# Delta layer: another assignment of heads to the quarters of TensorE for the answers, and a projection by column halves

## The edit

The 64x64 products of the answers from the state (`answer_state`) write output half j^h instead of half h; those of the answers from the chunk (`answer_new`) write the same halves, so for j = 1 the two heads of a pair stand in exchanged halves of OT. `project` makes one product for each batch j, 128 rows by 64 columns of weights into the output half j, and for j = 1 takes `wout_t`, a second copy of Wout in which the two heads of each pair have changed places. That copy is loaded at the start, in two transfers, and N_WEIGHTS counts them. The handover buffers hold one W2 instead of two when the experts start; the second is loaded when they start.

```diff
--- before.py
+++ after.py
@@ -163,7 +163,8 @@
         NK, NXC, NBETA = 3, 4, 4
         cst = hand.cst
         wk, wq, wv = (hand.w1[:, u] for u in range(3))
-        wout = sb("wout", [P, HP, D])
+
+        wout, wout_t = (sb(n, [P, HP, D]) for n in ("wout", "wout_t"))
         wbeta = sb("wbeta", [P, KD, H])
         bbeta = sb("bbeta", [P, H])
         x_ln = sb("x_ln", [P, 2, D])
@@ -249,7 +250,7 @@
         nc.all_engine_barrier()
 
         ident = cst[:, C_ID:C_ID + P]
-        N_WEIGHTS = 7
+        N_WEIGHTS = 9
         ALL_WEIGHTS = 16 * N_WEIGHTS
         COLUMNS = 2 * (SUB - 1)
         PIECES = sum(-(-(t.shape[0] // P) // EMPTY) for t in emptied)
@@ -309,6 +310,9 @@
             sp.dma_start(wq, Wq.rearrange("(k p) n -> p k n", p=P)).then_inc(weights, 16)
             sp.dma_start(wv, Wv.rearrange("(k p) n -> p k n", p=P)).then_inc(weights, 16)
             sp.dma_start(wout[:], Wout.rearrange("(a p) n -> p a n", p=P)).then_inc(weights, 16)
+            by_head = Wout.rearrange("(a h p) n -> h p a n", h=2, p=DH)
+            for h in range(2):
+                sp.dma_start(wout_t[HALF[h]], by_head[1 - h]).then_inc(weights, 16)
             sp.dma_start(cst[:, C_TRI:], consts[:, C_TRI:]).then_inc(gate_in, 16)
             sp.dma_start(wr[:], Wr.rearrange("(k p) n -> p k n", p=P)).then_inc(gate_in, 16)
 
@@ -372,9 +376,8 @@
                     sp.wait_ge(v_ps, NB)
                     for u in range(3):
                         sp.dma_start(hand.w1[:, u], W1[u].rearrange("(k p) f -> p k f", p=P)).then_inc(hand.w_in[u], 16)
-                        if u < 2:
-                            sp.dma_start(hand.w2[u][:].rearrange("p (f d) -> p f d", d=D),
-                                         W2[u].rearrange("(f p) d -> p f d", p=P)).then_inc(hand.w_in[u], 16)
+                    sp.dma_start(hand.w2[0][:].rearrange("p (f d) -> p f d", d=D),
+                                 W2[0].rearrange("(f p) d -> p f d", p=P)).then_inc(hand.w_in[0], 16)
 
             steps([(blocks_out, 1), (tokens, -2), (residual_rows, 2), (blocks_in, 1), (store, GATE),
                    (inverses_out, 1), (inverses_in, 1), (expert_weights, 2)])
@@ -863,7 +866,7 @@
                 since(pe, n_ok, b)
                 u = place(b)[0]
                 pe.wait_ge(q_ok, upto(b + 3))
-                tiles(lambda h, j, a: banks(d_ps)[HALF[h], j, a], lambda h, j, a: N[HALF[h], 2 * u + j, a],
+                tiles(lambda h, j, a: banks(d_ps)[HALF[j ^ h], j, a], lambda h, j, a: N[HALF[h], 2 * u + j, a],
                       lambda h, j, a: KQ[HALF[h], b % NK, a, j, 1], start=[0], stop=[])
 
             def new_state(b):
@@ -874,7 +877,7 @@
             def answer_new(b):
                 pe.wait_ge(p_ok, b + 1)
                 pe.wait_ge(u_ok, b + 1)
-                tiles(lambda h, j, a: banks(d_ps)[HALF[h], j, a], lambda h, j, a: U[HALF[j], h, a],
+                tiles(lambda h, j, a: banks(d_ps)[HALF[j ^ h], j, a], lambda h, j, a: U[HALF[j], h, a],
                       lambda h, j, a: PT[HALF[j], b % 2, h, a], start=[], stop=[HP - 1]).then_inc(o_ps, 1)
 
             def project(b):
@@ -882,8 +885,9 @@
                 since(pe, r_ok, upto(b + 2))
                 since(pe, w_ok, b)
                 for a in range(HP):
-                    last = pe.matmul(rest[:, 0, 0:D], OT[:, a].rearrange("p j t -> p (j t)"), wout[:, a],
-                                     start=(a == 0), stop=(a == HP - 1))
+                    for j in range(2):
+                        last = pe.matmul(rest[HALF[j], 0, 0:D], OT[:, a, j], (wout_t if j else wout)[:, a],
+                                         start=(a == 0), stop=(a == HP - 1))
                 last.then_inc(w_ps, 1)
 
             def m_turn(b):
@@ -1799,7 +1803,7 @@
     cap0, cap1 = int(1.25 * B * S / E_N), 160
     slots0, slots1 = scratch("slots0", [E_N * cap0, ROW]), scratch("slots1", [E_N * cap1, ROW])
     with ExitStack() as ctx:
-        hand = Handover(nc, ctx, "m0", cap0, slots0, C_PAIR, 2, 3 * HP * 2 * 2 * C)
+        hand = Handover(nc, ctx, "m0", cap0, slots0, C_PAIR, 1, 3 * HP * 2 * 2 * C)
         delta_layer(nc, consts, x, Wq, Wk, Wv, Wbeta, b_beta, Wout, (slots0, slots1), Wr, W1, W2, cap0, slots0, x2, hand)
         experts(nc, "m0", W1, None, W2, None, cap0, x2, hand)
         clear(nc, hand.held)
```

## The computation

```python
def step(W, inp):                                   # W: one 64x64 state for each batch and head
    q_t, k_t, v_t, b_t = inp
    pred = jnp.einsum('bhij,bhj->bhi', W, k_t)
    err = v_t - pred
    W_new = W + b_t[..., None, None] * jnp.einsum('bhi,bhj->bhij', err, k_t)
    o_t = jnp.einsum('bhij,bhj->bhi', W_new, q_t)
    return (W_new, o_t)
_, O = lax.scan(step, W0, xs)
out = jnp.moveaxis(O, 0, 1).reshape(B, T, H * D)
return out @ Wout

x = x + _L0_attn_ref(_layernorm(x), Wq, Wk, Wv, Wbeta, b_beta, Wout)
x = x + _L0_ffn_ref(_layernorm(x), Wr, W1, W2)      # 8 experts, top 1
x = x + _L1_attn_ref(_layernorm(x), ...)            # softmax attention
x = x + _L1_ffn_ref(_layernorm(x), ...)             # 8 experts, top 1
```

## Where the time went without the edit

| what | value |
|---|---|
| time, median of 3 (lowest to highest) | 3066.88 us (3065.01 to 3070.02) |
| the profiled execution: its time, its span | 3065.18 us, 3063.4 us |
| mean granted TensorE clock | 0.978 |
| TensorE matmul busy, whole span | 2868.0 us (94%) |
| VectorE, ScalarE, GpSimd busy | 1668.3, 1162.8, 467.9 us |
| TensorE busy in 500 to 800 us (delta layer's loop) | 281.61 of 300 us |
| VectorE busy in the same stretch | 198.82 us |
| DMA in the first 40 us | 11.83 MB, mean 296 GB/s, around 400 GB/s from 10 us on |

### Its profile

The page is one execution under the profiler, slowest core; times in us unless marked ns, Lnnn a source line. Parts: engine busy times, 40 slices in busy tenths (PEclk is TensorE's granted clock), DMA queues, the critical chain, the costliest instruction groups (busy, mean ns, idle before and its releaser), DMA issues. The chain is left out here.

```text
span 3063.4 us, 75789 instructions
## 1 busy us (share of the span) xinstructions
PE 2868.0 (94%) x32180; PEld 1824.6 (60%) x32180; DVE 1668.3 (54%) x3906; ACT 1162.8 (38%) x2019; POOL 467.9 (15%) x331
## 2 busy tenths in 40 slices
PE   5999999999999769996999999999999999999979
PEld 3777777777777547775444455444545445454556
DVE  3666666676767412222666546666466654656531
ACT  2333333333333100012555535555355553555321
POOL 1232333334343221111000000000000100001011
PEclk9999999999999979998999999999999999999979
DMA  6232323223232322204000001000010000000133
GB/s 184 43 63 47 60 48 57 53 49 70 57 68 45 103 98 93 93 15 117 1 1 1 1 1 42 1 8 6 1 42 1 6 1 20 9 1 1 69 97 103
DMA packets 354929, 135.78 MB, mean 44 GB/s; under 512 B 284491, under 2 KB 342710, under 8 KB 354594
## 3 DMA queue, kind: packets, MB, share of 16 engines
q1 hardware_dynamic: 335714, 98.85, 14.4%
q10 hardware_dynamic: 13120, 20.97, 2.1%
q0 software_dynamic: 5760, 11.12, 1.1%
HBM read 79.58 MB, written 55.28 MB: 44 GB/s over the span
## 5 line engine op out<-in xcount | busy, mean ns | idle before, releaser
L1340 ACT ACTIVATE at_E<-at_ring,at_ntop 128x1024 f32<-128x1024 f32 x512 | 570.4, 1114 | 723.2 <-DVE at_ntop L1439 723.0
L1439 DVE TENSOR_REDUCE at_ntop<-at_ring 128x1 f32<-128x1024 f32 x512 | 603.2, 1220 | 246.4 <-PE at_ring L1720 246.4
L1720 PE MATMUL at_ring<-m_rows,at_K 64*128 64x512 f32 x2048 | 510.2, 616 | 3.0 <-ACT at_E L1340 2.6
L1757 PE MATMUL at_mix<-at_E,at_Vs 128*64 128x512 f32 x2048 | 495.9, 605 | 0.0
L1720 PEld LDWEIGHTS at_ring<-m_rows,at_K 64*128 64x128 f32 x2048 | 176.6, 186 | 330.9 <-issue 167.3
L1676 PEld LDWEIGHTS at_ring<-m_w,m_w 128*128 128x128 f32 x1016 | 174.4, 191 | 203.9 <-issue 189.7
L1676 PE MATMUL at_ring<-m_w,m_w 128*128 128x256 f32 x1016 | 288.6, 408 | 0.6 <-ACT m_w L1322 0.6
L1757 PEld LDWEIGHTS at_mix<-at_E,at_Vs 128*64 128x64 f32 x2048 | 124.2, 136 | 181.2 <-issue 156.8
L603 DVE TENSOR_TENSOR dl_part<-dl_TB,dl_blk 128x1 f32<-128x1 f32 (+14 forms) x480 | 146.0, 304 | 150.6 <-DMA dl_blk<-dl_g_blocks 140.6
L1103 PE MATMUL m_bank<-m_w,m_hid 128*128 128x256 f32 (+1 forms) x896 | 198.4, 380 | 0.7 <-DVE m_hid L1043 0.7
L1446 DVE RECIPROCAL at_rsum<-at_esum 128x2 f32<-128x2 f32 x256 | 42.2, 165 | 272.5 <-ACT at_E L1340 268.1
(11 more groups left out here) (212 smaller groups left out, 3921.8 us busy)
## 6 DMA issues: line engine op xcount, KB each, us to landing
dl_g_blocks<-dl_G SPq DMA_DIRECT2D x64, 256.0 KB, 4.2
m_w<-L_ffn_W ACTq DMA_DIRECT2D x10, 1024.0 KB, 6.4
m_w<-L_ffn_w ACTq DMA_DIRECT2D x10, 1024.0 KB, 6.4
dl_t_blocks<-dl_TB SPq DMA_DIRECT2D x32, 256.0 KB, 2.2
slots<-dl_empty SPq DMA_DIRECT2D x25, 260.0 KB, 9.1
m_w<-L_ffn_W SPq DMA_DIRECT2D x6, 1024.0 KB, 10.5
m_w<-L_ffn_w SPq DMA_DIRECT2D x6, 1024.0 KB, 9.2
m_rows<-slots SPq DMA_DIRECT2D x8, 650.0 KB, 4.2
```

The lines of the kernel that those rows point to most:

```text
L1340: act.activation(E[:, i], ring[(2 * g + h) % 3][:].rearrange("p i s -> p (i s)"), ACT.Exp, bias=ntop[:, i:i + 1], accum_out=esum[:, i:i + ...
L1439: dve.tensor_reduce(ntop[:, i:i + 1], ring[(2 * g + h) % 3][:].rearrange("p i s -> p (i s)"), AX.X, ALU.max, negate=True).then_inc(ntop_ok, 1)
L1720: last = pe.matmul(ring[(2 * g + h) % 3][:, q], K[HEAD[h], n % 2, t * P:(t + 1) * P], Q[HEAD[h], n % 2, q * 512:(q + 1) * 512], start=True ...
L1757: last = pe.matmul(mix[HEAD[h], q], Vs[:, i], E[:, i, q * 512:(q + 1) * 512], start=(t == 0), stop=(t == TB - 1))
```

## Timing with the edit

About level: a run takes 0.46% more time than it did.

The change takes 3081.04 us (median of 15; 3078.15 to 3088.01) against 3067.97 us before (15 runs): ratio 1.0046, 95% interval 1.0037 to 1.0055, so 14 us slower. Each kernel is compared with runs of the kernel before from its own set (medians 3067.97, 3064.78 and 3072.42 us), and what it is slower or faster by is worked out from the ratio. The profiled execution took 3078.52 us, with a span of 3076.7 us against 3063.4.

The account below looks back on a forecast made before the run. TensorE was taken to bound the delta layer's steady loop, one chunk taking about 31 us of its queue. From 3066.9 us, minus 8 in the loop, plus 3 at the start, gave about 3062 us, range 3053 to 3069.

Parts of the forecast that it names:

- The projection, priced at nothing: Delta layer's output projection: 16 half-width products instead of 8 cost no change, as values take 3.65 us against 3.62.
- strongest counter-case: If T holds every chunk, the loop gains nothing; start and half products (0.1 us a chunk) leave 3073 us, slower.
- The start, priced at 3 us: Kernel start, where all engines wait for all weights: the second Wout copy, 1 MB, adds 3 us fully in the path.
- The answers' quarters, priced at 8 us: Answers from the state, on four quarters: transposes 0.4 us earlier a chunk, 12 us at most, about 8 kept.
- The wait for T: Next chunk's cross product sometimes waits for GpSimd's T: takes a third off the 12 us, leaving about 8 us.
- the W2 that is loaded later: Expert weights loaded later are wanted an expert later and cost nothing.

## Review

### Why the prediction was wrong

The time was forecast at 3062 us with a small gain, from 8 us won in the loop, nothing for the projection and 3 us lost at the start. It came out 14 us slower (ratio 1.0046, 1.0037 to 1.0055). The main cause is the split of the output projection into half-width products: with that part alone the kernel was 11.6 us slower (7.7 to 15.6).

**The projection, priced at nothing: this step failed.** The forecast compared the duration of the group, 3.62 us whole, with that of the values, another group on column halves, 3.65 us, and took the split as free. The group's own length was right (3.67 us), and so was its pace: one pair of half-width products each 0.216 us, like one whole-width product. What the comparison left out are the edges. The projection stands between the transposes for the gate and the rates (the product with Wbeta), which both use the array as 128x128, so using it as 128x64 put two more changes of shape into each chunk. From the start of the transposes to the start of the answers from the chunk it took 4.17 us before, and 4.52 us both with the whole change and with the split alone, in nearly every chunk. 0.35 us in 32 chunks is 11.2 us. That the changes of shape are the cause, and not the 16 products, was shown by moving the rates ahead of the projection: the same products with one change less took 4.33 us. In three chunks near the end, where there are no rates and the split adds only one change, it cost 0.15 us (3.97 us against 3.82). That the 0.19 us won back by the order reaches the whole time isn't shown: that kernel was 9.8 us slower than before (5.8 to 13.5), where the split alone was 11.6. The Trainium skill, "TensorEngine Tiling (Array Packing)", section "Key Properties", says that changing the tiling mode drains TensorE, while changing only the tile doesn't. The trace agrees in that every added change costs time, 0.15 to 0.20 us; that it is a drain which takes it, no run here shows. The forecast's own strongest counter-case had dearer half products in it, but at 0.1 us a chunk.

**The start, priced at 3 us: a term of the wrong size.** The second copy of the output weights, 1 MB, was priced at the rates of the first 40 us before the change, 296 to 400 GB/s. It lands in two transfers of 64 partitions, one for each half, and these moved 204 to 206 GB/s with the DMA engines busy throughout. VectorE's release moved from 19.30 to 24.82 us, and with the loads alone the kernel was 4.9 us slower (1.8 to 8.0). With the same bytes in the same packets of 1 KB in one transfer over all 128 partitions the rate was 359 GB/s and the release came at 21.93 us, 2.6 us later than before: the size that was forecast. The Trainium skill, "SBUF — State Buffer", section "Door 1: The DMA port swizzle", says that partitions 0 to 63 lie behind 8 of the 16 ports, and measures 196 GB/s for them at 1 MiB against 328 GB/s for 128. The trace agrees, with 204 against 359. The transfer for the second half was issued right behind the first and didn't raise the rate.

**The answers' quarters, priced at 8 us: right mechanism, gain too large.** It was right that the group shortens to about 1.1 us (1.97 to 1.11) and that VectorE's sum, which starts only when the product group ahead ends, eats much of it: the solve now waits 0.41 us for that sum in most chunks, 10 to 11 us in all. The solve starts 1.52 us behind the start of the answers, as the forecast had it. But the forecast let the transposes follow it by 0.98 us, which is read between two 64x64 groups; behind the solve the array changes to 128x128, and they follow by 1.09 us at the least. So 0.29 us are left in a chunk without stalls, and 0.25 us by the median, not 0.4. With this part alone the time was between 4.9 us faster and 0.9 us slower, so a gain isn't even established. Some may have been given back in stalls of TensorE in which it waited for nothing that the profile shows, 5.5 us before against 8.5 us.

**The wait for T, taken to eat a third of that gain: not borne out.** The forecast took the third off because TensorE sometimes waits in the next chunk for T, which GpSimd writes. With the new quarters alone this wait was 5.9 us between 120 and 1050 us, exactly as before. With the whole change it read 2.0 us, but 5.1 us with the same products and the copy awaited later, so it varies by itself. So does the wait for K, which VectorE writes: 33.2 us before and 37.5 after, but 31.8 and 37.5 us in the two kernels that change only loads. The stretch that holds both waits, from the 64x128 products of the gram to the transposes of the keys, contains none of the changed products and took 18.8 to 19.0 us a chunk in all eight kernels. Why the time won at the transposes, about 8 us in 32 chunks, shows as 1.8 us only stays open; the stalls may be a part of it.

**The sum.** 11.6 us for the split, 4.9 for the loads and -1.8 for the quarters make 14.7 us, against 14 measured. The whole change with the copy awaited late was 9.5 us slower (5.2 to 13.5), which agrees with the split and the quarters alone, 9.8. Between the last product of the delta layer and the end the shift stays at 13.3 us, so the W2 that is loaded later costs nothing; that step was right.

### What to carry to other kernels

Price a group of products from the start of its neighbour before to the start of its neighbour behind, not by its own duration: most of what a change of the array's shape costs lies outside the group, so keep products of one shape together, or leave a product whole where its neighbours are. Where a group on the critical engine gets shorter, look first for what it was covering; here a 1.22 us sum on VectorE took back 0.41 of the 0.86 us. Two loads that fill half of the partitions each took the bytes at little over half of the rate here (204 against 359 GB/s), and if all engines wait for one counter of loads, that isn't free.

### What the runs showed of the hardware

- A change of the shape in which TensorE's array is used costs time that no wait in the profile shows: 0.35 us for two more changes (128x128 to 128x64 and back) in a chunk, 0.19 us back for one less, 0.15 us where only one was added. The granted clock was 0.99 of 2.4 GHz in the loop (500 to 800 us) in all these kernels.
- Once under way, pairs of 128x64 products in float32 run at the pace of one 128x128 product, 0.216 us for 256 columns and one record.
- Two loads of 0.5 MB in 1 KB packets to 64 partitions each, issued back to back, move 204 to 206 GB/s; one of 1 MB to 128 partitions moves 359.
- Stalls with no visible cause come at regular places in TensorE's stream: in the trace before, for instance, at records 12403 and 13165, and at 18997 and 19758 of its products, 762 and 761 apart, which is three times 254 (others are 508 apart). Most show in groups of 64x64 products, a few in the projection and the transposes, and they are up to 1.6 us long (in the trace after). That they belong to the supply of instructions is a guess from this regularity; no run tested it.
